# Order of POOL's last sums, of the second to last tile's FFN, and of the router's small operations

## What was changed

POOL's last additions of the residual (`total`, tiles b and c of the FFN) are emitted later: b's behind tile c's FFN, c's behind tile d's `hm`, and c's waits for that. Both halves of tile c's FFN run their first eight matmuls ahead of `tr_h(c)`, and both ninth matmuls come behind tile d's `ln3`. In the router, the logits are read from PSUM ahead of the copy; two small operations between columns become operations with a scalar operand; and the cast of the indices moves from `gate_a` to the start of `gate_b`.

```diff
--- before.py
+++ after.py
@@ -783,6 +783,7 @@
             bfree[b] = ut_tok[n]
 
         adds = []
+        sums = []
 
         def norm_add(n, kind, out, x, ag, done, *toks):
 
@@ -790,7 +791,13 @@
             rt = ln_rstd(kind, n % 4, ag)
             if n < NT - 1:
                 yt = ln_apply("G", kind, n % 4, out[:], out[:], rt)
-                done(P.op("G", lambda g: g.tensor_tensor(out[:], out[:], x[:], ALU.add), yt, *toks), None)
+
+                def total(*more):
+                    done(P.op("G", lambda g: g.tensor_tensor(out[:], out[:], x[:], ALU.add), yt, *toks, *more), None)
+                if kind == "y" and n >= NT - 3:
+                    sums.append(total)
+                else:
+                    total()
                 return
 
             def half(i):
@@ -865,10 +872,10 @@
             s = n % 2
 
             def evict(pa, tok):
-                ev = P.op("V", lambda v: v.tensor_copy(hs[s][:, 0:NA], pa[:, 0:NA]), tok)
-                g_, i_ = gt[s], gi[s]
-                t0 = P.op("V", lambda v: v.tensor_tensor(lg[s][:, 0:6], hs[s][:, 112:118], rbias, ALU.add),
-                          ev, w_tok["lgpad"])
+                g_ = gt[s]
+                t0 = P.op("V", lambda v: v.tensor_tensor(lg[s][:, 0:6], pa[:, 112:118], rbias, ALU.add),
+                          tok, w_tok["lgpad"])
+                ev = P.op("V", lambda v: v.tensor_copy(hs[s][:, 0:112], pa[:, 0:112]))
                 t1 = P.op("V", lambda v: v.max(g_[:, 0:8], lg[s][:]), t0)
                 t2 = P.op("V", lambda v: v.tensor_scalar(g_[:, 8:9], g_[:, 0:1], -1.0, None, ALU.mult), t1)
 
@@ -888,20 +895,20 @@
             s = n % 2
             g_, i_ = gt[s], gi[s]
             m = P.op("V", lambda v: v.max(g_[:, 24:32], g_[:, 16:24]), hm_tok[n], w_tok["lgpad"])
-            a = P.op("V", lambda v: v.tensor_tensor(g_[:, 12:13], g_[:, 24:25], g_[:, 25:26], ALU.add), m)
+            a = P.op("V", lambda v: v.tensor_scalar(g_[:, 12:13], g_[:, 24:25], g_[:, 25:26], None, ALU.add), m)
             P.op("V", lambda v: v.max_index(i_[:], g_[:, 24:32], g_[:, 16:24]))
-            b = P.op("V", lambda v: v.scalar_tensor_tensor(g_[:, 13:14], g_[:, 9:10], 1e-6, g_[:, 12:13],
-                                                           ALU.mult, ALU.add), a)
-            P.op("V", lambda v: v.reciprocal(g_[:, 46:47], g_[:, 13:14]), b)
-            gate_mid[n] = P.op("V", lambda v: v.tensor_copy(g_[:, 14:16], i_[:, 0:2]))
+            b = P.op("V", lambda v: v.tensor_scalar(g_[:, 13:14], g_[:, 9:10], 1e-6, g_[:, 12:13],
+                                                    ALU.mult, ALU.add), a)
+            gate_mid[n] = P.op("V", lambda v: v.reciprocal(g_[:, 46:47], g_[:, 13:14]), b)
             done_at(("ga", n))
 
         def gate_b(n):
 
             s = n % 2
-            g_ = gt[s]
+            g_, i_ = gt[s], gi[s]
+            c = P.op("V", lambda v: v.tensor_copy(g_[:, 14:16], i_[:, 0:2]), gate_mid[n])
             P.op("V", lambda v: v.tensor_scalar(g_[:, 32:38], iota, g_[:, 14:15], g_[:, 24:25],
-                                                ALU.is_equal, ALU.mult), gate_mid[n])
+                                                ALU.is_equal, ALU.mult), c)
             d = P.op("V", lambda v: v.tensor_scalar(g_[:, 40:46], iota, g_[:, 15:16], g_[:, 25:26],
                                                     ALU.is_equal, ALU.mult))
             P.op("V", lambda v: v.tensor_copy(hm[s][:, 0:16], hs[s][:, 0:16]), hT_free[s])
@@ -1040,7 +1047,9 @@
         n_keep = len(filler)
         gates(c, 0)
         gates(c, 1)
-        filler += th_of(c) + y_of(c, 0) + y_of(c, 1)
+
+        y0, y1 = held(y_group(c, 0), lambda: state["tail"]), y_group(c, 1)
+        filler += y0[:8] + y1[:8] + th_of(c) + y0[8:] + y1[8:]
         n_keep = len(filler) - n_keep
 
         def last_tile():
@@ -1054,16 +1063,18 @@
             drain(0, 3.0)
             run(z_group(d, 0))
             run(z_group(d, 1))
-            drain(n_keep - 3)
+            drain(3)
             flush()
             ln3(d)
             drain(0)
+            sums.pop(0)()
             tr3(d)
             run(h_group(d))
             y0, y1 = y_group(d, 0), y_group(d, 1)
             run(y0[:8])
             gate_a(d)
             gate_b(d)
+            sums.pop(0)(hm_done[d])
             run(y1[:8])
             tr_h(d)
             run(y0[8:])
```

## The program it belongs to

```python
def attn(x, Wq, bq, Wk, bk, Wv, bv, Wl, bl, Wo, bo):      # 16 heads of 64
    q = heads(x @ Wq + bq)
    k = heads((x @ Wk + bk) @ Wl + bl)
    v = heads((x @ Wv + bv) @ Wl + bl)
    p = softmax(einsum('bhqd,bhkd->bhqk', q, k) / 8)
    return merge(einsum('bhqk,bhkd->bhqd', p, v)) @ Wo + bo

def ffn(x, ...):
    base = x @ base_W.T + base_b
    shared = (x @ shared_A.T) @ shared_B.T                 # rank 16
    gate = softmax(x @ router_W.T + router_b)              # 6 experts
    topk_w, topk_i = top_k(gate, 2)
    w = sum(one_hot(topk_i, 6) * topk_w)
    w = w / (sum(w) + 1e-6)
    h = einsum('bsi,eri->bser', x, routed_A)               # rank 16 each
    return base + shared + einsum('bser,eor,bse->bso', h, routed_B, w)

x = x + layernorm(attn(layernorm(x)))                      # x: (16, 2048, 1024)
x = x + layernorm(ffn(layernorm(x)))
```

## Where the time went without the edit

| what | value |
|---|---|
| time, median of 3 runs (range) | 1411.11 us (1410.6 to 1411.94) |
| profiled execution, its time | 1412.82 us |
| profiled execution, span of the slowest core | 1411.3 us |
| PE / ACT / DVE / POOL busy | 93% / 74% / 50% / 31% |
| chain that ended last, by engine | PE 76%, DVE 7%, issue 5%, ACT 5%, DMA 3%, POOL 2% |
| line 891, 32 times: shortest / median / longest | 158 / 160 / 2045 ns |
| line 896, 32 times: shortest / median / longest | 149 / 546 / 2332 ns |
| line 903, 32 times: shortest / median / longest | 276 / 282 / 2100 ns |
| store of a tile of the output, issue to landing | 3.1 us |
| last attention matmuls on PE end at | 1370.9 us |

### Its profile

One profiled execution on the slowest core, in us unless ns is written; L12 is line 12 of the kernel. 1 busy time (PEld: TensorE's weight loads), 2 busy tenths in 40 slices (PEclk: granted clock), 3 DMA queues, 4 the chain that ended last, 5 costly groups with the idle time before them and its releaser, 6 DMA issues.

```text
span 1411.3 us, 43965 instructions; the slowest of 8 cores (1407.9 to 1411.3 us)
## 1 busy us (share of the span) xinstructions
PE 1317.9 (93%) x17392; PEld 818.0 (58%) x17392; DVE 705.3 (50%) x1679; ACT 1042.0 (74%) x1138; POOL 433.5 (31%) x598
## 2 busy tenths in 40 slices
PE   6899999999999999999998999989999999998883
PEld 2456666666666666665555655555555555555551
DVE  0562434323332323232335676677777667667665
ACT  0367777777777777777777888878888888887651
POOL 5220101000010100000004555555556555465633
PEclk9999999999999999999999999999999999999997
DMA  9950112202020110123852212321222221222011
GB/s 131 232 162 6 54 30 73 64 17 59 15 62 19 47 43 26 25 78 92 113 114 64 77 59 72 121 71 60 77 78 82 91 77 45 86 69 86 23 62 45
DMA packets 67129, 98.90 MB, mean 70 GB/s; under 512 B 30208, under 2 KB 43904, under 8 KB 66416
## 3 DMA queue, kind: packets, MB, share of 16 engines
q1 hardware_dynamic: 56944, 83.03, 19.5%
q0 software_dynamic: 9984, 13.06, 6.8%
HBM read 76.56 MB, written 32.57 MB: 77 GB/s over the span
## 4 chain that ended last, share of the span: by engine, by line
PE 76%; DVE 7%; issue 5%; ACT 5%; DMA 3%; POOL 2%; DVEq 0%; SPq 0%; POOLq 0%; ACTq 0%
PE fb L379 34%; PE sc L1122 17%; PE av L1154 15%; ACT p_sb L1139 4%; PE fb L431 4%; DMA wvT_sb<-wvT 2%; DVE gt L896 1%; PE sc L379 1%; DVE x L812 1%; PE fb L853 1%; DMA xst<-x 1%; PE fb L776 1%; PE sc L1124 1%; POOL wl_sb L67 1%; PE fb L324 1%
## 5 line engine op out<-in xcount | busy, mean ns | idle before, releaser
L1139 ACT ACTIVATE p_sb<-sc 128x1024 bf16<-128x1024 f32 x1024 | 991.0, 1021 | 261.3 <-PE sc L1124 258.2
L1154 PEld LDWEIGHTS av<-v_sb,p_sb 128*128 128x128 bf16 x8192 | 320.8, 97 | 97.1 <-issue 2.3
L1122 PE MATMUL sc<-q_sb,k_sb 64*128 64x256 bf16 (+1 forms) x2176 | 330.6, 265 | 16.0 <-ACT p_sb L1139 14.5
L1154 PE MATMUL av<-v_sb,p_sb 128*128 128x65 bf16 x8192 | 340.1, 193 | 0.5 <-issue 0.5
L1124 PE MATMUL sc<-q_sb,k_sb 64*128 64x256 bf16 (+1 forms) x2176 | 332.8, 266 | 0.0
L1122 PEld LDWEIGHTS sc<-q_sb,k_sb 64*128 64x128 bf16 x2176 | 149.6, 94 | 82.8 <-issue 46.8
L266 POOL TENSOR_SCALAR rsa<-sta 128x1 f32<-128x1 f32 x32 | 7.3, 227 | 523.9 <-DVE sta L261 357.4
L1124 PEld LDWEIGHTS sc<-q_sb,k_sb 64*128 64x128 bf16 x2176 | 146.3, 94 | 0.0
L379 PE MATMUL fb<-wo_sb,ut 128*128 128x512 bf16 x496 | 136.1, 381 | 4.9 <-DVE gt L890 3.3
L379 PE MATMUL fb<-bw_sb,x3fm 128*128 128x512 bf16 x480 | 135.6, 383 | 1.0 <-DVE x3fm L251 0.9
L379 PE MATMUL fb<-xfm,wq_sb 128*128 128x512 bf16 x512 | 129.5, 381 | 0.0
(11 more groups left out here) (172 smaller groups left out, 1478.5 us busy)
## 6 DMA issues: line engine op xcount, KB each, us to landing
xst<-x SPq DMA_DIRECT2D x64, 512.0 KB, 5.2
out<-y_sb SPq DMA_DIRECT2D x31, 512.0 KB, 3.1
urow<-u_scr SPq DMA_DIRECT2D x30, 256.0 KB, 5.2
u_scr<-u SPq DMA_DIRECT2D x64, 64.0 KB, 2.1
q_scr<-kq SPq DMA_DIRECT2D x32, 128.0 KB, 2.5
q_sb<-q_scr SPq DMA_DIRECT2D x4, 1024.0 KB, 8.3
u_scr<-u_sb SPq DMA_DIRECT2D x7, 512.0 KB, 3.6
wkT_sb<-wkT POOLq DMA_DIRECT2D x8, 256.0 KB, 11.6
```

The lines of the kernel that those rows point to most:

```text
L1122: t.matmul(sc[slot][:, ci * w:(ci + 1) * w], k_sb[0:64, j, c * 128:(c + 1) * 128], qa[0:64], start=True, stop=True, tile_position=(0, 0))
L1139: exp_tok[g] = P.op("S", lambda a: a.activation(ps[:], sc[slot][:], AF.Exp, bias=-SHIFT, scale=1.0), tok, av_tok.get(g - 4))
L1154: r = t.matmul(av[u % 2][:, o:o + 65], ps[:, p0:p0 + 128], v_sb[:, j, c * 130 + h * 65:c * 130 + (h + 1) * 65], start=(s == 0 and h == 0 a ...
```

## Measured

The kernel now needs 0.81% less time.

The changed kernel takes 1399.63 us (median of 6 runs, 1399.45 to 1400.41) against 1410.92 us before (median of 6, beside it): ratio 0.9919, 95% interval 0.9907 to 0.9932, that is 11.3 us or 0.8% faster, and 4.2 us below the lower end of the forecast range. The profiled execution took 1399.45 us, with a span of 1397.9 us on its slowest core (core 5). The profiled execution of before (1412.82 us) was 1.9 us above the median beside it, so the difference of the two spans, 13.4 us, overstates the gain by about 2 us.

A forecast was written before the change was run, and what follows sets the result against it. PE was taken as 99% busy to about 1371 us, the 40 us tail's chain of waits as deciding. 3.5 us for x3fm's copy plus 1.9 and 0.3 gave 5.7, less 0.5 and 0.6: 4.6 us won, 1406.5 us, range 1403.8 to 1409.4.

The forecast's parts named there:

- the tail: Last 40 us, where waits run through VectorE's router operations, PE and VectorE; the new order was to win 4.6 us there.
- the router hides behind attention: Up to about 1371 us, with PE 99% busy, the router's reordering wins nothing, within 2 us either way.
- the copy of tile d's x3fm: In the tail on VectorE, this copy was to come at about 1387.8 instead of 1391.35 us: 3.5 us won.
- 1.9 + 0.3 - 0.5 = 1.7 us: Behind tile d's x3fm copy: second stall (1.9 us) and copy of hs (0.3 us) leave the chain; 0.5 us off for the cast.
- The 0.5 us in it: Tail: 0.5 us taken off for the cast, now in the chain and perhaps blocked by tile b's sum.
- The FFN matmuls of tile d at lower speed: Tail: 0.6 us taken off because tile d's first FFN matmuls may run at half speed for longer.
- The lever that the forecast built on: Tail: tile c's 16 FFN matmuls fill the 5.75 us that PE idles before tile c's transpose.
- The way to the other side: Tile b's late sum blocks tile d's router 2.3 us, its store holds the output buffer: 1412.5 us; slower overall given 0.04.

## Afterwards

### Why the prediction fell short

The forecast was 1406.5 us, within 1403.8 to 1409.4; the kernel takes 1399.63 us. The direction was right and the size was missed by 6.9 us. One step makes more than all of that; the tail, which came out 0.7 us smaller than forecast, goes a little way against it.

**The step that failed: "the router hides behind attention", worth nothing within 2 us.** The forecast gave the router's new order nothing while attention runs, since PE was read as 99% busy up to 1371 us. That holds for the first sequence (626.3 of 630 us from 70 to 700 us on core 4). The 40 slices of the profile's page only say 90% or more, and 80 to 90% in five of them behind 740 us; in the stretch from 760 to 1275 us PE of core 4 was busy for 487.8 of 515 us, 94.7%, and 496.3 us or 96.4% after. The main cause of the measured gain lies there: before, the router's small VectorE operations stood blocked behind POOL's scalings and sums for 51.4 us in all, in the changed kernel for 9.2 us, and with the router's edits alone the kernel took 1400.65 us against 1410.9 us. From tile 0's `gate_a` to tile 25's the kernel before needs 514.8 us, the changed one and the router's edits alone both 505.0 us. The list of PE's waits in that stretch, which the forecast did not read, pointed to the price: 11.3 us on core 4 in which PE's transposes of the normed tile waited for a copy that VectorE made behind those operations. With the tail's new order alone this wait stayed (11.7 us), and so did the 514.8 us.

**What blocked them** is shown by ends that coincide: a cast of two elements ends with POOL's sum after 2.33 us, where its shortest execution takes 0.15 us. On core 4, 56 executions of the router's operations took over 0.06 us longer than the shortest of their line, 50.8 us in all, and each of the 56 ends within 0.06 us of the end of a scaling or a sum on POOL. What frees the two additions is the form: with one element and a scalar operand they take 0.21 us in all 32 executions, in the middle of a sum of POOL too. The Trainium skill, page "SBUF — State Buffer", section "Who interferes with whom", says that a VectorE instruction with two SBUF inputs (against a GpSimd instruction that reads SBUF), or one in a two-port mode (which copy, cast and tensor_scalar can enter), fully blocks while GpSimd holds the pair of ports that they share; this case's trace agrees: 2.33 us for the cast, 2.04 us for the addition of two columns. The Trainium skill's page "VectorE: DVE Perf Modes", section "What auto-detection actually checks", names for the two-port mode a single source and a destination in SBUF whose outermost dimensions other than one are both even or equal; the trace agrees in so far as the additions on one element with a single tensor input were never blocked (212 to 217 ns) and a cast of two elements was.

**Which of the edits.** They overlap. With the cast moved out of `gate_a` alone the stretch from tile 0 to tile 25 is 9.4 us shorter (1404.0 us in all), with the two scalar forms alone 7.8 us shorter (1402.6 us): in the tile that was looked at the cast, no longer late, slips in between POOL's scaling and its sum. Both together with the logits read from PSUM win 9.7 us; that last edit was not measured alone. Moving `gate_a` behind the copy, with nothing else changed, removes the 11.3 us of waits by name and wins 2.3 us there: the blocked time (49.3 us) then delays the next copies. The lost time is not proportional to the blocked time (20.8 us removed for 7.8 us, 22.9 us for 9.4 us, 42.2 us for 9.7 us); how the one turns into the other stays open.

**The tail was about right in size, in part by luck.** Forecast were 4.6 us; from the end of the last attention matmul to the end the cores take 36.4 us instead of 40.3 us (medians), 3.9 us less. In the forecast's terms: the copy of tile d's x3fm was to come 3.5 us sooner and came 2.5 us sooner, measured on core 4 from the start of tile d's output projection (1373.24 to 1391.35 us before, 1362.05 to 1377.69 us after). From that copy to the end of `hm` were to go 1.9 + 0.3 - 0.5 = 1.7 us and went 1.4 us (7.9 to 6.4 us). The 0.5 us in it, for the cast in tile d's router, were not needed: the cast took 0.17 us on every core, where 0.15 us is the shortest. That was close: on core 4 it started 0.13 us before POOL's late sum ended, and with tile c's FFN in its old order it took 0.93 to 1.01 us. The FFN matmuls of tile d at lower speed were put at 0.6 us, and the transpose of `hm` follows 0.37 us behind `hm` on core 4, where it was 0.15 us (1.2 us on core 5).

The lever that the forecast built on, tile c's matmuls filling PE's idle time of 5.75 us, gave little: without it the changed kernel's tail has a median of 37.1 us, 0.7 us more (on three cores 2.0 us). The router's edits alone bring the tail to 38.2 us, the tail's new order alone to 36.9 us; these 2.1 and 3.3 us overlap. As differences of medians, taken in one order, 2.1 us come from the router's edits, 1.1 us from POOL's late sums and 0.7 us from the FFN's halves in front.

**The way to the other side** that was named, a late sum whose store holds tile d's output buffer, does not bind: on all eight cores VectorE's last copies into that buffer wait for PE, not for the store. With the late sums and the FFN's new order but the old router a wait of 0.70 us is put down to the store on four cores; on the other four VectorE waits the same 0.70 us for PE, so it cost nothing that can be seen. The late sum did run beside tile d's router, as feared, but VectorE lost next to nothing to it.

**Not all of it arrives.** Between tile 25 and tile 30 the changed kernel takes 102.6 us where the kernel before takes 101.8 us (medians; the cores differ by up to 2.8 us, so this loss is not resolved). Won 9.7 us, lost 0.8 us, won 3.9 us make 12.8 us of the 13.4 us between the two spans. The metric shows 11.3 us; the other 2.1 us are the distance of the two profiled executions from the medians of their kernels.

### What to carry to other kernels

A small operation of VectorE can cost what POOL is doing (up to 2.33 us here), not its own 0.16 us: look for operations whose longest execution is many times their shortest and whose end coincides with the end of a POOL instruction, and give them one element and a scalar operand, or a PSUM input, or a place where POOL is quiet. Read the list of PE's waits in every long stretch before writing it off as hidden; a digit that says 90% or more left 11 us of waits there. Judge such a change by the time between two fixed instructions inside the trace, here the same within 0.5 us on all cores of either kernel, rather than by the ends alone.

### What was not expected of the hardware

A late operation can collect a second wait: held by POOL's scaling for 0.75 us (0.91 us where 0.16 us is usual), the chain arrived at the cast just as POOL's sum began, and paid 2.2 us more; not held, the cast went through in the gap of 0.15 us between the two.

Filling PE's idle time early made its later work slower. In the changed tail PE waits 2.60 us and 2.19 us after the halves of tile c's FFN, its granted clock is 0.50 of full speed from 1374 to 1382 us on core 4, that is 1.2 GHz, and tile d's sixteen matmuls then take 5.39 us on core 4 and 6.22 us on core 5, against 3.61 us before and 3.61 us (core 5) with the halves in their old order. The busy time by engine of core 4 from 1375 to 1390 us in the changed kernel (start and end, length, then PE, PEld, DVE, ACT and POOL with their instructions, and PE's granted clock, the DMA share and GB/s):

```profile
1375.00:1390.00 15.00, 7.79 (x35) 3.72 (x35) 8.74 (x28) 1.63 (x3) 7.67 (x8) 0.73 0.17 70
```

The granted clock, 0.73 of full speed, is a mean of that stretch: part of it passed at 1.2 GHz and part at 2.4 GHz (1.00 from 1384 to 1388 us).
